# Order of three loads in the DMA issue queue of a batched attention and mixture-of-experts kernel

**Trace summary.** The page is one execution under the profiler, slowest core; times in us unless marked ns, Lnnn a source line. Parts: engine busy times, 40 slices in busy tenths (PEclk is TensorE's granted clock), DMA queues, the critical chain, the costliest instruction groups (busy, mean ns, idle before and its releaser), DMA issues. The chain is left out here.

```text
span 1300.7 us, 34391 instructions
## 1 busy us (share of the span) xinstructions
PE 1224.5 (94%) x10259; PEld 1022.2 (79%) x10259; DVE 773.9 (59%) x2422; ACT 670.2 (52%) x1636; POOL 672.6 (52%) x1073
## 2 busy tenths in 40 slices
PE   3699999999999999999999985899999999999997
PEld 2467777777777777777777753899999999999996
DVE  3468998989989898999989895111211212111111
ACT  4267767676776767677677651333232332323331
POOL 4336667676666667666666633333343333333323
PEclk9899999999999999999999996899999999999999
DMA  4545556565556656565665545799999999999993
GB/s 119 139 124 164 158 165 178 144 171 159 165 154 172 169 153 166 156 167 151 172 168 146 155 145 189 219 325 329 323 329 317 329 320 325 323 318 325 323 299 52
DMA packets 262020, 273.32 MB, mean 210 GB/s; under 512 B 16208, under 2 KB 247376, under 8 KB 261968
## 3 DMA queue, kind: packets, MB, share of 16 engines
q1 hardware_dynamic: 249680, 253.78, 65.3%
q0 software_dynamic: 12288, 18.88, 6.7%
HBM read 219.65 MB, written 52.43 MB: 209 GB/s over the span
## 5 line engine op out<-in xcount | busy, mean ns | idle before, releaser
L887 DVE TENSOR_REDUCE mx<-sm_ps 128x2 f32<-128x512 f32 x512 | 340.2, 682 | 45.2 <-PE sm_ps L466 43.4
L762 ACT ACTIVATE prob<-st_ps 128x512 f32<-128x512 f32 x512 | 295.3, 594 | 39.4 <-PE st_ps L476 35.5
L1247 POOL DMA_INDIRECT out<-prob,idx x64 | 101.9, 1592 | 256.2 <-DMA out<-prob,idx 175.1
L466 PE MATMUL sm_ps<-k_stack,q_stack 96*128 96x256 bf16 x1024 | 201.4, 279 | 12.5 <-DMA k_stack<-k_dram 9.9
L476 PE MATMUL st_ps<-q_stack,k_stack 98*128 98x256 bf16 x1024 | 197.4, 274 | 1.5 <-DMA q_stack<-neg 1.0
L834 ACT ACTIVATE prob<-st_ps,b1c 128x128 f32<-128x128 f32 x256 | 73.0, 367 | 159.2 <-PE st_ps L679 159.2
L834 ACT ACTIVATE prob<-sm_ps,b1c 128x128 f32<-128x128 f32 x256 | 72.9, 368 | 157.6 <-PE sm_ps L679 157.6
L489 PE MATMUL av_ps<-prob,v_ones 128*32 128x256 f32 x2048 | 138.7, 389 | 0.0
L466 PEld LDWEIGHTS sm_ps<-k_stack,q_stack 96*128 96x128 bf16 x1024 | 81.7, 100 | 64.1 <-issue 29.6
L1067 DVE TENSOR_SCALAR pick<-picks 128x128 fp32r (+1 forms) x64 | 15.0, 234 | 195.5 <-PE wd_ps L693 97.8
L679 PEld LDWEIGHTS sm_ps<-prob,w1r 128*128 128x128 f32 x1024 | 120.9, 194 | 2.5 <-DVE prob L1065 0.9
(11 more groups left out here) (179 smaller groups left out, 2225.5 us busy)
## 6 DMA issues: line engine op xcount, KB each, us to landing
w1r<-in_L_ffn_w SPq DMA_DIRECT2D x64, 1024.0 KB, 8.0
w2r<-in_L_ffn_w SPq DMA_DIRECT2D x64, 1024.0 KB, 7.7
q_dram<-q_parts SPq DMA_DIRECT2D x32, 384.0 KB, 2.8
k_dram<-k_parts SPq DMA_DIRECT2D x32, 384.0 KB, 3.2
q_stack<-q_dram SPq DMA_DIRECT2D x64, 192.0 KB, 3.5
k_stack<-k_dram SPq DMA_DIRECT2D x64, 192.0 KB, 3.2
rows_dram<-rows SPq DMA_DIRECT2D x32, 320.0 KB, 2.5
xb<-in_x SPq DMA_DIRECT2D x32, 256.0 KB, 3.6
```

The lines of the kernel that those rows point to most:

```text
L466: last = mm(sm_ps[h % 2][:, t], q_stack[p][0:ROWS, h, t * P:(t + 1) * P], k_stack[p][0:ROWS, h, :], start=True, stop=True)
L762: nc.scalar.activation(prob[quad % 2][:, s % 4], st_ps[s % 2][:], ACT.Exp, scale=float(HD) ** -0.5).then_inc(prob_s, 1)
L887: v.tensor_reduce(mx[b1_.parity][:, :, s], sm_ps[s % 2][:], AX.X, ALU.max).then_inc(mx_s, 1)
L1247: g.indirect_dma_start(out_rows[:, :], bass.IndirectOffsetOnAxis(ap=idx[r][:], axis=0), y[r % YS], None, compute_op=ALU.add).then_inc(y_ou ...
```

**Old kernel.**

| | before |
|---|---|
| median of 3 runs | 1307.64 us (1302.51 to 1310.86) |
| the profiled execution's own time | 1302.51 us |
| its span | 1300.7 us |
| PE, PEld busy | 94%, 79% |
| DVE, ACT, POOL busy | 59%, 52%, 52% |
| hardware queue q1, share of 16 DMA engines | 65.3% |

**Reference program.**

```python
q = (x @ q_w + q_b).reshape(B, N, H, hd).transpose(0, 2, 1, 3)
kv = (cond @ kv_w + kv_b).reshape(B, condN, 2, H, hd)
k = kv[:, :, 0].transpose(0, 2, 1, 3)
v = kv[:, :, 1].transpose(0, 2, 1, 3)
attn = jnp.einsum('bhnd,bhmd->bhnm', q * scale, k)
attn = jax.nn.softmax(attn, axis=-1)
out = jnp.einsum('bhnm,bhmd->bhnd', attn, v)
out = out.transpose(0, 2, 1, 3).reshape(B, N, C)
return out @ proj_w + proj_b
...
h = jax.nn.gelu(jnp.einsum('ecd,edh->ech', buf, w1) + b1[:, None, :], approximate=False)
y = jnp.einsum('ech,ehd->ecd', h, w2) + b2[:, None, :]
...
x = x + _L0_xattn_ref(_layernorm(x, axis=-1), ctx_768, ...)
x = x + _L0_ffn_ref(_layernorm(x, axis=-1), ...)
```

**Patch.** In each iteration SyncE issues the two loads of the negated maxima (`load_neg(b1_, 0)`) ahead of the three loads of the keys (`load_k(b0, 0)`) instead of behind them. No data, size or wait is changed.

```diff
                 if b0.valid:
                     store_parts(b0, k_dram, k_parts, k1_s, kp_s, k_out)
                     load_q(b0, 0)
+                if b1_.valid:
+                    load_neg(b1_, 0)
                 if b0.valid:
                     load_k(b0, 0)
-                if b1_.valid:
-                    load_neg(b1_, 0)
                 if b3.valid:
                     wait(sp, x1_s, b3.n + 1)
                     settle(sp)
```

**After the run.** Change in run time: +0.69%.

The changed kernel takes 1316.11 us (median of 11 runs, 1312.51 to 1320.28) against 1306.64 us before (11 runs, 1302.51 to 1310.86). The ratio is 1.0069 with a 95% interval of 1.0055 to 1.0084: the change costs 9.5 us.

What follows compares the result with a forecast made beforehand. The prediction took TensorE to bound the attention stage, with 0.5 us of stall at step 0 in some 31 iterations, 15 us, cut to 13 us for absorption. It forecast 1320.5 us, range 1305 to 1330 us.

Steps and rivals of the forecast that it cites:

- TensorE bounds the stage: Steady attention: TensorE is busy 594.6 of 600 us, so maxima arriving some 2.3 us earlier are waited for only a few times.
- The keys are late by what does not fit in the idle time: SyncE's queue: copies of 1.46 us overrun about one idle us, so key loads begin 0.75 us later.
- Slack of the keys about 0.2 us: Before step 0: last key load lands at 423.9, TensorE takes keys at 424.13; about 0.5 us of delay becomes stall.
- only "a little" is absorbed: TensorE stall at step 0: 0.5 us in some 31 iterations gives 15 us, of which 13 us are taken as loss.
- VectorE has caught up and holds TensorE less: After a stall, VectorE, busy 542 of 600 us, has caught up, so a little of the 15 us may be absorbed.
- The way to the other side, about 1304 us,: Step 0: landing read half a us too late, or faster key loads; nothing stalls, maxima waits vanish, about 1304 us.

**Why the prediction was right, and which terms were mis-sized.**

The main cause of the measured outcome: SyncE issues in order, and two copies of the negated maxima put ahead of the key loads made those loads start 0.75 us later in the mean of the iterations. TensorE, which bounds the attention stage, then stood for the keys at step 0, the first of the 16 head steps of an iteration. In the steady 600 us its wait for them went from 0.7 us to 12.5 us (25 times, 0.5 us each), and the kernel went from 1306.64 to 1316.11 us.

The forecast was 1320.5 us in a range of 1305 to 1330 us, a loss of 13 us where 9.5 us were measured. The direction and the path were right, but 0.7% lies in the class within 1%, to which it gave 0.40, and not in that of slower by over 1%, to which it gave 0.55.

- **TensorE bounds the stage, so earlier maxima buy little.** Right. Over 600 us TensorE had waited for the maxima only 1.0 us, and that wait is gone after the change. With only the first part of the maxima moved ahead, so that the keys kept their time, the kernel took 1307.77 us against 1307.20.
- **The keys are late by what does not fit in the idle time, forecast as 0.75 us.** Right: 0.75 us in the mean of 26 iterations. In the steady 600 us of the kernel before SyncE had waited 24.6 us, in 27 waits of about 0.9 us, for the key store to land. It is the second row here, from the waits of its queue. In the kernel after that row no longer exists.

```profile
SPq L92 <- POOL k_parts L1122: 59.0, 26, 2.5
SPq L294 <- DMA k_dram<-k_parts: 24.6, 27, 1.1
```

  In the kernel before the wait stands in SyncE's own queue, 0.9 us each time, and everything behind it in program order stands too. The Trainium skill says this of the queue ("DMA: Bandwidth & Descriptors", Anatomy of one DMA): a semaphore wait is served by the issuing sequencer, ahead of the dispatch, not by the DMA engines. The trace agrees, with these 0.9 us.
- **Slack of the keys about 0.2 us, so a stall of about 0.5 us.** The stall came out, its working in part by luck. The interval ahead of step 0 (from the first matmul of step 15's last product to the first of step 0) grew from 0.92 to 1.46 us, by 0.54 us. But the forecast took as slack the whole time from the landing of the last key load to that matmul, 0.2 us in its row and 0.19 us in the mean. After the change, when TensorE waits for the keys, this time is still 0.14 us: so much passes between a landing and the matmul that waits for it. Only 0.05 us was slack. Another 0.14 us came back because the three key loads took 3.80 us from the first issue to the last landing instead of 3.94 us. The forecast had named this, with fewer query loads in flight, as a way to no loss, and left it out of its sum. Why they landed sooner stays open. Before the change the last query load landed 2.0 us after the first key load was issued, and after it 1.2 us; but with one more 4 KB copy ahead of the keys it is 0.6 us, and the key loads took 3.90 us.
- **Of 0.5 us in each of 31 iterations, 15 us in all, only "a little" is absorbed: 13 us remain.** This is the term that was mis-sized. 9.5 us remain, 0.31 us of the 0.54 us per iteration, so 0.23 us were absorbed in each. Two unrelated 4 KB copies in place of the maxima made the keys 0.46 us late and lengthened the interval ahead of step 0 by 0.38 us, for a loss of 0.12 us; one more of them on top of the change made the keys 1.32 us late and lengthened it by 1.21 us, for a loss of 0.97 us. So 0.26 and 0.24 us were absorbed there. Within the 0.06 us of the timing, the reserve is thus a constant of about 0.25 us per iteration and not a share of the stall. The traces show it directly: the rest of the iteration, from step 0 to that last product, takes 21.67, 21.63 and 21.62 us in the three kernels with a stall, however long it is, and 21.78 us in the fastest run of the kernel before and 22.00 us with only the first part of the maxima ahead.
- **The reason given for it: VectorE has caught up and holds TensorE less.** Not shown. TensorE's wait for VectorE's reductions went from 7.0 to 6.3 us in 600 us, 0.03 us per iteration. What vanished are small waits at L498 and L529 (the transposes of the row maxima and of the normalised tokens), for which the profile names no releaser, and the wait for the negated maxima: 5.4 us in 600 us before the change and 0.4 us after it. With only the first part of the maxima ahead, a kernel without the stall, those at the same two transposes are 12.5 us. So they vary from run to run, 0.2 to 0.5 us per iteration, and bracket the 0.25 us. That they are the whole reserve, and what ends them, is argued from these rows and was not tested by itself.
- **The way to the other side, about 1304 us,** rested on a landing read half a microsecond too late or on faster key loads. The first was not so: TensorE's idle time ahead of step 0 ends with the key load in the trace of each kernel that delays it. The second came, but with 0.14 us, where 0.5 us of stall had to go.

The Trainium skill's rule on spreading DMAs over several issuing engines ("DMA: Bandwidth & Descriptors", Rules for kernel authors) is that it brings no bandwidth and only saves sequencer issue time. No run here moved a DMA to another engine. But issue time is the very thing that was short here: copies of 4 KB cost by the 0.55 to 0.7 us that each holds the queue.

**What to carry to other kernels.**

In an in-order issue queue, a wait for another transfer is free room, and its size can be read: here 0.9 us, in which one small copy fits (no loss) and two do not (9.5 us). Before moving a DMA ahead of another, compare its issue time with that room, and the spill with the slack of what stands behind it, read from the landing and from the first use. Take off the time that passes between landing and use even when the engine waits, here 0.14 us of an apparent 0.19. Then allow for a reserve: on an engine that is busy 99% of the stage, the first 0.25 us of stall per iteration still disappeared in a shorter rest of the iteration, and all beyond it came back as time.

**What the runs showed of the hardware.**

- A DMA of 4 KB held SyncE's queue longer than a key load of 64 to 192 KB. The copies of the maxima, from 8 partitions into one, took 0.65 us of issue each in the median; the 4 KB fillers, from 16 partitions into one, 0.54 and 0.58 us in the two kernels that have them; the key loads, from DRAM into 16 to 48 partitions, 0.30 to 0.42 us in the median. The 128 KB query loads, issued right behind a store, vary: 0.43 to 0.58 us.
- A matmul that waits for a DMA began 0.14 us after the landing in the mean, 0.12 or 0.16 us in nearly every iteration of the three kernels with a stall.
- The 4 KB filler took 1.8 us (median) from issue to landing in the kernel with one, and 2.9 us in the kernel with two, where it is issued right behind the query loads; 64 KB key loads took 3.2 to 3.4 us. The Trainium skill gives about 2.0 us of fixed cost per DMA ("DMA: Bandwidth & Descriptors", Anatomy of one DMA, measured on the GpSimd path); the 1.8 us for 4 KB are near it, the 2.9 us are not.
- Two iterations of the profiled run after were long for another reason. In busy times by stretch, the granted clock is 0.93 in the first of these rows, between the two levels of 1.2 and 2.4 GHz on average, and 1.00 in the iteration ahead of it, in which TensorE was busy 22.30 of 22.83 us:

```profile
725.06:750.52 25.46, 23.77 (x218) 18.05 (x219) 19.98 (x62) 15.93 (x35) 15.31 (x27) 0.93 0.47 128
702.23:725.06 22.83, 22.30 (x219) 17.44 (x218) 20.35 (x64) 15.89 (x35) 15.56 (x27) 1.00 0.53 143
```

  The other, 77.52 to 101.53 us, took 24.01 us, also at 0.93, where the kernel before took 21.95 us at 1.00 for the same iteration. Together they are some 5 us of the 18.4 us between the two spans. What made the clock fall there was not tested.
